# Transposing z by DMA in place of TensorE in an RWKV-style layer, with the first two phases in another order

### Which function is being tuned?

```python
def ffn(x, W_r, W_k, W_v, mu_r, mu_k):        # x: layernorm of the input
    x_prev = jnp.concatenate([zeros, x[:, :-1, :]], axis=1)
    xr = mu_r * x + (1.0 - mu_r) * x_prev
    xk = mu_k * x + (1.0 - mu_k) * x_prev
    r = jax.nn.sigmoid(xr @ W_r.T)
    return r * (jnp.square(jax.nn.relu(xk @ W_k.T)) @ W_v.T)

def attn(x, ...):                              # x: layernorm of the input
    k, v, r = (mixed x) @ Wk.T, (mixed x) @ Wv.T, sigmoid((mixed x) @ Wr.T)
    # per head: num = sa + exp(u + k) * v;  den = sb + sum(exp(u + k))
    #           sa = ew * sa + exp(k) * v;  sb = ew * sb + sum(exp(k))
    return (r * num / den) @ Wo.T

x = x + 0.5 * ffn(layernorm(x))                # x: (16, 2048, 1024)
x = x + attn(layernorm(x))
x = x + 0.5 * ffn(layernorm(x))
```

### What was edited?

Phases are counted from 0. The z of phases 0 to 2 is still transposed by TensorE; from phase 3 on SyncE issues a DMA transpose from the normed tile `ztm` straight into the channel-major z, so that the transposes in TensorE's queue and the copies out of PSUM are gone there. Where the input of the next phase is ready early enough, two of its four tiles are normed in the phase ahead; in an attention phase all four are normed between the tanh of the r chunks. The first two phases now run the k stage of both, then r and v of the first, then r and v of the second. The identity and the second phase's k activations lie in the space of the weight `wot`, which is therefore loaded after the second phase; the reciprocal of the denominator moves from `ztm` into the space of a gate buffer, and the gates have three buffers in place of four.

```diff
+def n_early(p):
+    return 2 if p < NPH and not is_attn(p - 1) else 0
...
-        o = BLK * (j % 4)
+        o = BLK * (j % 3)
         return X[slot_no(p, 0)][:].bitcast(F32)[:, o:o + BLK]
-    rden = ztm[0][:].bitcast(F32)
+    def rden_of(p):
+        return X[slot_no(p, 0)][:].bitcast(F32)[:, 3 * BLK:4 * BLK]
...
         def k_stage(p, name):
-            f0 = fill_no(p)
+            f0 = k_fill(p)
             for j in range(8):
                 chunk(p, 0, name, j, f0 + j).then_inc(sK, 1)
-                if j % 2 == 1 and 0 < p < NPH - 1:
-                    transposes(p + 1, j // 2)
-        def ffn(p):
-            f0, fi = fill_no(p) + 8, ffn_no(p)
-            k_stage(p, "fwkt")
+        def ffn_rest(p):
+            f0, fi = rv_fill(p), ffn_no(p)
             t_.wait_ge(vX, 8 * (mix_no(p) + 2))
             x = xslot(p, 1)
             for t in range(4):
                 c = slice(128 * t, 128 * (t + 1))
                 token_tile(p, t, f0 + 4 * t, lambda cc: x[:, cc, c],
                            "fwrt").then_inc(sR, 1)
+                if p == 1 and t == 0:
+                    transposes(2, 0)
+                    transposes(2, 1)
                 if t == 0:
-                    if p == 0:
-                        for u in range(4):
-                            transposes(1, u)
                     t_.wait_ge(vKa, 8 * fi + 8)
-                token_tile(p, t, f0 + 4 * t + 2, lambda cc: ka(cc)[:, c],
+                token_tile(p, t, f0 + 4 * t + 2, lambda cc: ka(p, cc)[:, c],
                            "fwvt").then_inc(sV, 1)
+                if p == 1 and t == 0:
+                    transposes(2, 2)
+                    transposes(2, 3)
...
+        k_stage(0, "fwkt")
+        for t in range(4):
+            transposes(1, t)
+        k_stage(1, "fwkt")
+        ffn_rest(0)
+        ffn_rest(1)
+        for p in range(2, NPH):
             if is_attn(p):
                 attn(p)
             else:
-                ffn(p)
+                k_stage(p, "fwkt")
+                ffn_rest(p)
...
+        def first_two():
+            for j in range(8):
+                square(0, j)
+                if j < 4:
+                    stats(1, j)
+            for cc in range(8):
+                mix(1, 0, cc)
+            for j in range(8):
+                square(1, j)
+                mix(1, 1, j)
+            for t in range(4):
+                gated_tile(0, t)
+                residual(0, t)
+                stats(2, t)
+            for t in range(4):
+                gated_tile(1, t)
+                if t == 1 or t == 2:
+                    mix(2, 0, 4 * t - 4)
+                    mix(2, 0, 4 * t - 3)
+                residual(1, t)
+                if t == 1 or t == 2:
+                    mix(2, 0, 4 * t - 2)
+                    mix(2, 0, 4 * t - 1)
+                stats(3, t)
+            for cc in range(4):
+                mix(2, 1, cc)
...
+        def tile_transposed(n):
+            if n < 4 * PET:
+                s_.wait_ge(sT, n + 1)
+            else:
+                s_.wait_ge(sTd[n % 2], 16 * ((n - 4 * PET) // 2 + 1))
...
+        def z_by_pe(p):
+            column_before(p)
+            evict_z(p, 0)
+            norm(p, 2)
+            evict_z(p, 1)
+            norm(p, 3)
+            evict_z(p, 2)
+            evict_z(p, 3)
+        def first_two():
+            norm(0, 0)
+            norm(0, 1)
+            z_by_pe(0)
+            for m in range(2):
+                for cc in range(8):
+                    mu_z(0, m, cc)
+            for j in range(8):
+                relu(0, j)
+            norm(1, 0)
+            norm(1, 1)
+            z_by_pe(1)
+            for cc in range(8):
+                mu_z(1, 0, cc)
+            for j in range(8):
+                relu(1, j)
+                mu_z(1, 1, j)
+            for t in range(4):
+                tanh_tile(0, t)
+                if t >= 2:
+                    norm(2, t - 2)
+            tanh_tile(1, 0)
+            z_by_pe(2)
+            tanh_tile(1, 1)
+            for cc in range(4):
+                mu_z(2, 0, cc)
+            tanh_tile(1, 2)
+            for cc in range(4, 8):
+                mu_z(2, 0, cc)
+            tanh_tile(1, 3)
+            for cc in range(8):
+                mu_z(2, 1, cc)
...
         def ffn(p):
-            fi, q, nx = ffn_no(p), p + 1, p + 2
-            f0 = fill_no(p)
+            q, nx = p + 1, p + 2
             for j in range(8):
-                s_.wait_ge(sK, 8 * p + j + 1)
-                s_.activation(ka(j), bank(f0 + j), AF.Relu).then_inc(aK, 1)
-                if p > 0:
-                    after_k(p, j)
-            if p == 0:
-                norm(1, 0)
-                norm(1, 1)
-                evict_z(1, 0)
-                norm(1, 2)
-                evict_z(1, 1)
-                norm(1, 3)
-                evict_z(1, 2)
-                evict_z(1, 3)
+                relu(p, j)
+                if j == 1:
+                    norm(q, 2)
+                elif j == 4:
+                    norm(q, 3)
+                elif j == 7:
+                    column_before(q)
             for cc in range(8):
                 mu_z(q, 0, cc)
             for t in range(4):
-                s_.wait_ge(sR, 4 * fi + t + 1)
-                if t >= 2:
-                    s_.wait_ge(vR, 4 * p + t - 1)
-                elif p > 0:
-                    s_.wait_ge(vR, 4 * p)
-                s_.activation(th(t), banks(f0 + 8 + 4 * t), AF.Tanh,
-                              scale=0.5).then_inc(aTf, 1)
+                tanh_tile(p, t)
                 if t < 2:
                     for cc in range(4):
                         mu_z(q, 1, 4 * t + cc)
-                else:
+                elif t - 2 < n_early(nx):
                     norm(nx, t - 2)
...
             ai, q, nx = attn_no(p), p + 1, p + 2
             f0 = fill_no(p)
+            rden = rden_of(p)
+            mu_z(p, 2, 0)
             for j in range(8):
                 s_.wait_ge(sK, 8 * p + j + 1)
                 if j == 4:
                     s_.wait_ge(vR, 4 * p)
                 s_.activation(ek(j), bank(f0 + j), AF.Exp).then_inc(aK, 1)
-                mu_z(p, 2, j)
-                after_k(p, j)
+                if j < 7:
+                    mu_z(p, 2, j + 1)
             for j in range(8):
                 s_.wait_ge(sAr, 8 * ai + j + 1)
-                if j >= 4:
-                    s_.wait_ge(vG, 8 * ai + j - 3)
+                if j >= 3:
+                    s_.wait_ge(vG, 8 * ai + j - 2)
                 s_.activation(gate(p, j), rbank(p, j), AF.Tanh,
                               scale=0.5).then_inc(aTa, 1)
                 if j == 1:
@@ -678,27 +811,21 @@
                     s_.wait_ge(aD, 2 * ai + 1)
                     s_.activation(rden, rden, AF.Exp,
                                   scale=-1.0).then_inc(aD, 1)
+                elif j >= 2 and j < 6:
+                    norm(q, j - 2)
+                elif j == 6:
+                    column_before(q)
             for cc in range(8):
                 mu_z(q, 0, cc)
             for cc in range(4):
                 mu_z(q, 1, cc)
-            norm(nx, 0)
-            norm(nx, 1)
+            for t in range(n_early(nx)):
+                norm(nx, t)
...
+            if p == 1:
+                g.wait_ge(sT, 4 * PET)
+                g.wait_ge(sV, 8)
+                weight("wot", 0, 8)
...
+        def transposed(p, t):
+            if p < PET or p >= NPH:
+                return
+            n = 4 * p + t
+            if t == 0:
+                y.wait_ge(vX, 8 * mix_no(p - 1))
+                y.wait_ge(aM, 8 * mix_no(p - 1))
+                y.wait_ge(aZ, 2 * p - 2)
+            y.wait_ge(aN, n + 1)
+            y.dma_start_transpose(
+                z3[seq_of(p)][:, :, LEAD + 128 * t:LEAD + 128 * (t + 1)],
+                ztm[n % 2][:]).then_inc(sTd[n % 2], 16)
+        def stored(p, t):
+            s, b = seq_of(p), block_of(p)
+            y.wait_ge(vR, 4 * p + t + 1)
+            y.dma_start(out_d[rows(p, t), :],
+                        rtile(p, t)).then_inc(sStore[s][t], 16)
+            if b + 1 < NBLK:
+                y.wait_ge(sStore[s][t], 16 * (b + 1))
+                y.dma_start(rtile(p, t),
+                            x_d[rows(p + 2, t), :]).then_inc(sLoad[s][t], 16)
         for p in range(NPH):
+            for t in range(n_early(p + 1), 4):
+                transposed(p + 1, t)
             if p % 6 < 4:
-                continue
-            s, b = seq_of(p), block_of(p)
-            for t in range(4):
-                y.wait_ge(vR, 4 * p + t + 1)
-                y.dma_start(out_d[rows(p, t), :],
-                            rtile(p, t)).then_inc(sStore[s][t], 16)
-                if b + 1 < NBLK:
-                    y.wait_ge(sStore[s][t], 16 * (b + 1))
-                    y.dma_start(rtile(p, t),
-                                x_d[rows(p + 2, t), :]).then_inc(sLoad[s][t],
```

(134 more changed lines are left out.)

25 lines of the change are left out of this document (14 added, 11 removed).

### What does the profiler show before the change?

How to read it: one execution, slowest core, us unless ns; L and a number is a source line. 1 busy time by engine, 2 the same in 40 slices (tenths; PEclk the granted TensorE clock), 3 DMA queues, 4 the chain that set the end, 5 groups by cost and what they waited for, 6 DMA issues and landing times.

```text
span 1284.1 us, 19535 instructions; the slowest of 8 cores (1279.5 to 1284.1 us)
## 1 busy us (share of the span) xinstructions
PE 1190.4 (93%) x5904; PEld 552.6 (43%) x5904; DVE 946.4 (74%) x1507; ACT 724.8 (56%) x1044; POOL 321.5 (25%) x476
## 2 busy tenths in 40 slices
PE   2899998989999998989999999898999999989898
PEld 1444443444444443434444444343444444444443
DVE  3567897976765889896667678988766767989743
ACT  5656637374576645546645764645566566373731
POOL 5610342511011152430011016161101103425100
PEclk9999998999999999999999999899999999999999
DMA  9993000003200000001230000000222000000011
GB/s 189 184 165 57 1 1 1 1 5 128 99 34 1 1 1 1 1 1 58 75 132 1 1 1 1 1 1 1 105 77 82 1 1 1 1 1 2 1 66 66
DMA packets 17812, 49.60 MB, mean 39 GB/s; under 512 B 2224, under 2 KB 2352, under 8 KB 17712
## 3 DMA queue, kind: packets, MB, share of 16 engines
q1 hardware_dynamic: 9648, 33.68, 7.5%
q0 software_dynamic: 8064, 14.68, 7.5%
HBM read 46.26 MB, written 16.78 MB: 49 GB/s over the span
## 4 chain that ended last, share of the span: by engine, by line
PE 66%; DVE 14%; issue 10%; ACT 8%; POOL 1%; DMA 0%; DVEq 0%; ACTq 0%; SPq 0%; POOLq 0%
PE G L296 27%; PE G L309 17%; PE G L311 17%; DVE S L520 4%; PE Tp L278 4%; DVE G L526 3%; DVE X L425 3%; ACT ztm L575 2%; ACT X L605 2%; ACT zfm L590 2%; ACT E L629 1%; DVE R L533 1%; DVE small L525 1%; DVE small L413 1%; DVE small L414 1%
## 5 line engine op out<-in xcount | busy, mean ns | idle before, releaser
L425 DVE SCALAR_TENSOR_TENSOR X<-zfm,small,X 128x512 bf16<-128x512 bf16 x448 | 318.0, 746 | 50.8 <-ACT X L605 50.4
L605 ACT ACTIVATE X<-zfm,sml_s 128x512 bf16<-128x512 bf16 x448 | 287.3, 710 | 22.4 <-PE G L296 22.4
L296 PE MATMUL G<-X,fwkt_s 128*128 128x512 bf16 x1024 | 240.4, 388 | 4.8 <-DVE X L425 4.2
L575 ACT ACTIVATE ztm<-R,small 128x1024 bf16<-128x1024 f32 x96 | 118.7, 1237 | 152.6 <-POOL small L728 152.6
L309 PE MATMUL G<-fwvt_s,E 128*128 128x512 bf16 x512 | 195.2, 381 | 0.0
L311 PE MATMUL G<-fwvt_s,E 128*128 128x512 bf16 x512 | 195.0, 381 | 0.0
L311 PE MATMUL G<-fwrt_s,X 128*128 128x512 bf16 x512 | 194.7, 380 | 0.0
L309 PE MATMUL G<-fwrt_s,X 128*128 128x512 bf16 x512 | 194.7, 380 | 0.0
L722 POOL TENSOR_SCALAR small<-small 128x1 f32<-128x1 f32 x96 | 24.3, 253 | 680.4 <-DVE small L416 674.5
L296 PEld LDWEIGHTS G<-X,fwkt_s 128*128 128x128 bf16 x1024 | 100.2, 100 | 123.9 <-issue 19.6
L450 DVE SCALAR_TENSOR_TENSOR E<-E,G 128x1024 f32<-128x1024 f32 x64 | 78.1, 1220 | 99.8 <-PE G L311 99.8
(11 more groups left out here) (59 smaller groups left out, 1416.0 us busy)
## 6 DMA issues: line engine op xcount, KB each, us to landing
R<-x SPq DMA_DIRECT2D x32, 512.0 KB, 3.5
out<-R SPq DMA_DIRECT2D x32, 512.0 KB, 2.7
fwkt_s<-fwkt POOLq DMA_DIRECT2D x8, 256.0 KB, 9.9
fwrt_s<-fwrt POOLq DMA_DIRECT2D x8, 256.0 KB, 18.9
fwvt_s<-fwvt POOLq DMA_DIRECT2D x8, 256.0 KB, 28.5
wkt_s<-wkt POOLq DMA_DIRECT2D x8, 256.0 KB, 17.8
wvt_s<-wvt POOLq DMA_DIRECT2D x8, 256.0 KB, 27.4
wrt_s<-wrt POOLq DMA_DIRECT2D x8, 256.0 KB, 35.7
```

The lines of the kernel that those rows point to most:

```text
L296: last = t_.matmul(bank(f), w3[name][:, j, 128 * cc:128 * (cc + 1)], x[:, cc, :], start=cc == 0, stop=cc == 7)
L425: v.scalar_tensor_tensor(x, z3[seq_of(p)][:, cc, 0:BLK], omu_ap(p, m, cc), x, ALU.mult, ALU.add).then_inc(vX, 1)
L575: s_.activation(ztm[n % 2][:], rtile(p, t), AF.Identity, bias=rn[n % 4][:, 1:2], scale=rn[n % 4][:, 0:1]).then_inc(aN, 1)
L605: s_.activation(xslot(p, m)[:, cc, :], z3[seq_of(p)][:, cc, 1:BLK + 1], AF.Identity, scale=mu_ap(p, m, cc)).then_inc(aM, 1)
```

### What were the times without the change?

| | |
|---|---|
| device time, median of 3 runs | 1284.21 us |
| the profiled execution | 1285.62 us |
| its span on the slowest core | 1284.1 us |
| spans of the 8 cores | 1279.5 to 1284.1 us |
| TensorE matmul busy | 1190.4 us (93%) |
| VectorE busy | 946.4 us (74%) |
| ScalarE busy | 724.8 us (56%) |
| GpSimd busy | 321.5 us (25%) |
| transposes of z on TensorE (L278) | 768, in 96 groups of eight |
| copies of z out of PSUM (L590) | 96 of 1016 ns |

### Faster or slower?

Run time went down by 1.3%.

The changed kernel takes 1265.97 us where the kernel before takes 1283.93 us (medians of four runs each). The ratio is 0.9865, with a 95% interval of 0.9845 to 0.9884: some 18 us faster, well short of the 59 us forecast.

What follows compares the result with a forecast made beforehand. The prediction took TensorE to bound the kernel, busy 1190 of 1284 us. Savings of 82 us, less 15 for VectorE, less 8 for the start, gave about 59 us: 1225 us expected, eight times in ten 1195 to 1275.

Steps and rivals of the forecast that it cites:

- Transposes and their waits, 82 us: TensorE's queue: removing 84 groups of eight transposes saves 38 us, waits around them 26.5 and 17.3 us, together 82 us.
- VectorE's limit, put at 15 us: Places where VectorE becomes the limit, as in a block's second attention phase: 15 us of the saving does not come back.
- The start, put at 8 us: Reordered first two phases: nothing stands between the two k stages, the second starts at the mixes' pace; costs 8 us.
- The price of a DMA transpose: Time of a 128x1024 tile's DMA transpose, priced by no row; ScalarE awaits all four tiles before its multiplications by mu.
- the feared case: 13 feed-forward phases: serial transposes, some 10 us each, fourth about 15 us late; 195 us lost, about 1420 us; slower 0.15.

### Why the prediction held in direction and failed in size

**The main cause.** Taking the transposes out of TensorE's queue made the k stages 94 us shorter, but only 18 us of it reached the end. In the attention phases VectorE was the next limit, right behind: 43.8 of the 45.5 us gained there came back in the stage after, 25.0 of them as waits for VectorE's mixes. At the block ends the loads of the next input, which now share SyncE's program with the transposes, came late and cost 22.5 us. The new order of the first two phases cost 11 us. The time lies inside the forecast range of 1195 to 1275 us, but as a gain of under 2%, which had been given one chance in ten.

**Transposes and their waits, 82 us: the mechanism was right, the size too small.** The forecast was 38 us of transposes and 44 us of waits around them. All these are gone. (The 84 groups made the z of phases 3 to 23 and stood in the k stages of phases 2 to 22; the forecast's count is right, its "phases 3 to 22" is not.) The k stages gained 94 us. The 12 us beyond the forecast go for the most part with the clock. Before, the k stages with the long waits ran at a lower granted clock, 0.86 to 0.92 of full speed in those of the second attention phases and of the phases behind them; after, all of phases 2 to 23 ran at 1.00. The k stage of the second attention phase, before and after (busy time of PE, PEld, DVE, ACT and POOL, then the granted clock, the DMA share and GB/s):

```profile
498.80:522.60 23.80, 18.48 (x96) 8.64 (x95) 21.07 (x34) 18.62 (x28) 5.25 (x11) 0.86 0.00 1
503.90:518.80 14.90, 14.24 (x66) 6.16 (x63) 14.57 (x25) 8.71 (x15) 5.21 (x12) 1.00 0.00 1
```

**VectorE's limit, put at 15 us: this is the step that failed.** It measured 43.8 us. The forecast set the phase's 68.1 us against 58 us of matmuls, saw that VectorE works almost without a pause there, and kept 15 us without working out when that work ends. What decides is when VectorE's own work ends. In the changed kernel it does not pause from 496.9 to 526.3 us in the second attention phase, and TensorE's r chunk takes its eight inputs at VectorE's pace. The end of that work in VectorE's timeline:

```profile
522.51 0.68 DVE L556 TENSOR_TENSOR S<-S,E 128x512 f32<-128x512 f32 x1
523.11 0.74 DVE L465 SCALAR_TENSOR_TENSOR X<-zfm,small,X 128x512 bf16<-128x512 bf16 x1
523.77 0.68 DVE L556 TENSOR_TENSOR S<-S,E 128x512 f32<-128x512 f32 x1
524.37 0.74 DVE L465 SCALAR_TENSOR_TENSOR X<-zfm,small,X 128x512 bf16<-128x512 bf16 x1
525.04 0.68 DVE L556 TENSOR_TENSOR S<-S,E 128x512 f32<-128x512 f32 x1
525.64 0.74 DVE L465 SCALAR_TENSOR_TENSOR X<-zfm,small,X 128x512 bf16<-128x512 bf16 x1
```

Sums of exponentials (L556) and mixes (L465) follow one another without a gap. The denominator product came 22.9 us after the start of the k stage, before 25.6: the removal of the transposes was worth 2.7 us there, whatever TensorE gained. The trace of the kernel before already held this bound. There VectorE does the same work from 491.7 to 524.0 us, and its only pauses in it, all for ScalarE's exponentials, are these:

```profile
512.51 0.69 DVE L480 TENSOR_TENSOR S<-S,E 128x512 f32<-128x512 f32 x1 [0.23 <-ACT E L665]
518.25 0.69 DVE L480 TENSOR_TENSOR S<-S,E 128x512 f32<-128x512 f32 x1 [0.53 <-ACT E L665]
520.42 0.69 DVE L480 TENSOR_TENSOR S<-S,E 128x512 f32<-128x512 f32 x1 [0.82 <-ACT E L665]
522.64 0.69 DVE L480 TENSOR_TENSOR S<-S,E 128x512 f32<-128x512 f32 x1 [0.87 <-ACT E L665]
```

They add up to 2.45 us, so with VectorE's work unchanged hardly more than that could come back up to the denominator product, of the 9 us that the k stage gained.

With the mixes of the r input cut to one column, which leaves out part of the computation, the changed kernel fell by 25 us, to 1245 us, and the kernel before stayed where it was. That removes 25 of the 43.8 us. With the short mixes the r chunk still runs at VectorE's pace (4.4 us in place of 1.7), and the stage's granted clock in the second attention phases is still 0.91 to 0.97; how the rest divides between the two is not shown. About 5 us of the 43.8 belong to the start: the new order leaves four more mixes for the first attention phase, whose stage took 35.1 us, and 29.5 to 30.0 with the old order.

TensorE, fed so slowly, also lost its clock here. In the stretches of this stage of the changed kernel (busy time of each engine, PEclk the granted clock as a share of full speed):

```profile
518.80:526.90 8.10, 3.42 (x8) 0.96 (x9) 7.58 (x12) 0.33 (x1) 0.00 (x0) 0.80 0.00 0
526.90:531.20 4.30, 4.30 (x11) 1.55 (x11) 2.17 (x5) 0.60 (x1) 1.50 (x1) 0.58 0.00 2
531.20:548.50 17.30, 17.30 (x82) 7.80 (x80) 14.02 (x25) 11.32 (x13) 12.91 (x10) 1.00 0.24 46
```

After 8 us in which it was busy for 3.4, the clock stands at 0.58 of full speed on average, a mix of the 2.4 GHz and the 1.2 GHz level. The denominator product and the next chunk then take 4.36 us (526.90 to 531.26), where the same pair took 2.63 before (524.40 to 527.03): 1.7 us more. Over the whole stage the granted clock of the second attention phases was 0.86 to 0.91, where it was 1.00 before.

**The start, put at 8 us: right in kind, 11.3 measured.** The forecast was that nothing fills the gap between the first two k stages and that the second starts at the pace of the mixes. Only the transposes of the second sequence stand there: from 46.0 to 58.8 us TensorE is busy for 3.7 us, at a granted clock of 0.62 on average, and the second k stage then takes 18.3 us at 0.80, in place of 13.8 at 1.00. With the old order and the DMA transposes the kernel took 1258.67 us, by its ratio 10 us less than the changed kernel.

**The price of a DMA transpose: the feared case did not come, but a loss came for which the sum had no term.** The forecast left open whether a tile lands within a few us or after 10, and feared that late transposes would hold ScalarE's multiplications by mu, and behind them the tanh that frees the banks. A tile lands in 3.1 us. Yet 22.5 us were lost in the feed-forward phases around the block ends, by another road: there the next input is loaded, late loads held the norms, and the norms held the relus behind them in ScalarE's program. This is the second step that failed: the forecast did not ask what the transposes would stand among in SyncE's program. SyncE now runs a store, the wait for its landing, the load behind it and two transposes, each waiting for a norm, in one program. SyncE's timeline in phases 4 and 5 of the changed kernel:

```profile
307.79 1.22 SPq L918 DMA_TRANSPOSE zfm<-ztm  x1
309.11 0.51 SPq L926 DMA_DIRECT2D out<-R  x1
314.01 0.33 SPq L930 DMA_DIRECT2D R<-x  x1
314.44 1.22 SPq L918 DMA_TRANSPOSE zfm<-ztm  x1
315.77 0.50 SPq L926 DMA_DIRECT2D out<-R  x1
322.82 0.33 SPq L930 DMA_DIRECT2D R<-x  x1
```

These two stores, each issued 1.3 us behind a transpose, are followed by their loads after 4.9 and 7.0 us; the two stores before them, with no transpose near, after 2.8. That is not all of it: over the whole trace the stores 1.3 us behind a transpose took 3.0 to 7.0 us, and some with none near took up to 5.4, against 2.7 to 4.0 in the kernel before. At the next block end the order of the program delays as well: the third tile was ready at 655.7 us, but its store was issued at 658.5, behind a transpose that had waited for a norm. In phase 5 the last load is issued 10.6 us into the k stage that began at 312.2; before it was 6.3. VectorE's statistics wait for it, then GpSimd's part, then ScalarE's norm, with relus behind it in order; and TensorE stops for the squares:

```profile
323.28 1.24 ACT L656 ACTIVATE ztm<-R,small 128x1024 bf16<-128x1024 f32 x1 [6.74 <-POOL small L855]
...
330.39 1.24 ACT L656 ACTIVATE ztm<-R,small 128x1024 bf16<-128x1024 f32 x1 [4.41 <-POOL small L855]
...
335.03 5.00 ACT L706 ACTIVATE X<-zfm,sml_s 128x512 bf16<-128x512 bf16 x8
```

```profile
333.98 0.59 PE L341 MATMUL G<-fwvt_s,E 128*128 128x512 bf16 x1 [4.31 <-DVE E L477]
```

The multiplications by mu start 22.8 us after the k stage did. Without the stores of the first three blocks, which leaves out part of the work, they start 18.9 us after it, TensorE waits 0.4 us, and the kernel takes 1243 us. So there is hardly any slack in this chain: two waits of ScalarE for the statistics, some 3.5 us each, stand in it even when the loads are early. Two other arrangements were worse than the changed kernel, and their traces agree with this. With all stores and loads ahead of the transposes the kernel took 1294.65 us: the transposes were late, and ScalarE stood for 9.3 us at a norm that needed a buffer. With the transposes issued by ScalarE it took 1292.98 us: the loads were on time (VectorE waited 4.3 us for them, 26.7 in the changed kernel), but each issue took 1.25 us of that chain.

**What stays open.** The three losses were each removed by itself, not together, so that they add up is not shown. Nor is it shown how much of the late loads comes from the order of SyncE's program and how much from the slower landing of the stores, nor what makes some stores land slowly that have no transpose near. With the old order of the first two phases four cores gained some 10 us more than the other four, and the reason is open.

### What carries over to other kernels?

Before you price work taken off the busiest engine, find in each stage when the next engine's own work for that stage ends: that time, not the busy share, caps the gain, and the pauses of that engine on the way there, here 2.45 us, can be read before anything is built. Cutting a suspected second limit in both kernels shows it at once, here 25 us in one and nothing in the other. A transfer moved to another queue joins that queue's program, with all its waits; look at what it will stand behind, and what will stand behind it.

### What did the runs show of the hardware?

A DMA transpose of a 128x1024 bf16 tile within SBUF landed 3.1 us after its issue (median of 84, 3.0 to 7.3 us) and held the issuing engine for 1.22 us (SyncE) or 1.25 us (ScalarE). The Trainium skill gives 1309 ns for a 128x128 transpose by DMA (VectorE: DVE Perf Modes, "The three transpose paths"). Eight of those one after the other would be 10.5 us, an estimate from that page; the trace does not agree with such a sum, as the whole tile of eight squares landed in 3.1 us.

The same page's table puts TensorE's 128x128 transpose at 390 ns. The rows of the kernel before show eight of them in 0.45 us when they follow one another, so here too the single figure does not add up for a row of them.
